# Value blocks computed with keys on partitions, in place of computed and transposed ones, in a fused embedding, attention and MLP kernel

**Profiler page.** How to read it: one execution, slowest core, us unless ns; L and a number is a source line. 1 busy time by engine, 2 the same in 40 slices (tenths; PEclk the granted TensorE clock), 3 DMA queues, 4 the chain that set the end, 5 groups by cost and what they waited for, 6 DMA issues and landing times.

```text
span 141.3 us, 3487 instructions
## 1 busy us (share of the span) xinstructions
PE 118.9 (84%) x1197; PEld 89.0 (63%) x1197; DVE 114.1 (81%) x442; ACT 87.7 (62%) x253; POOL 62.9 (44%) x101
## 2 busy tenths in 40 slices
PE   6999998899998999989999888987969969893100
PEld 6689897455676666657776767985324768792000
DVE  3057778769999888895999878989999978688891
ACT  4001224786558999988999949541999909800380
POOL 5011185102902549999795765009980006910000
PEclk9999999999999999999999999999999999999755
DMA  4999998000000000000000000000000000000057
GB/s 123 256 336 404 283 243 274 3 0 0 2 5 0 7 0 2 5 0 5 0 9 0 5 0 0 0 7 0 0 0 0 0 0 5 0 0 0 0 194 244
DMA packets 4468, 8.52 MB, mean 60 GB/s; under 512 B 507, under 2 KB 2651, under 8 KB 4452
## 3 DMA queue, kind: packets, MB, share of 16 engines
q1 hardware_dynamic: 4308, 7.73, 17.8%
q10 hardware_dynamic: 144, 0.59, 1.3%
HBM read 6.77 MB, written 1.55 MB: 59 GB/s over the span
## 4 chain that ended last, share of the span: by engine, by line
DVE 34%; PE 29%; ACT 16%; POOL 10%; issue 7%; ACTq 1%; POOLq 1%; DVEq 0%
DVE hmaxs L1291 8%; ACT arena_b L921 7%; PE PS L600 5%; POOL arena_b L486 4%; PE PS L684 3%; PE PS L586 3%; PE PS L855 3%; PE PS L677 3%; ACT arena_e L928 2%; POOL xln L493 2%; DVE arena_a L1131 2%; PE PS L670 2%; ACT arena_a L985 2%; DVE bn L1019 2%; DVE ymins L1335 2%
## 5 line engine op out<-in xcount | busy, mean ns | idle before, releaser
L921 ACT ACTIVATE arena_b<-arena_a,negmax 128x128 f32<-128x128 f32 x64 | 25.0, 396 | 1.9 <-DVE negmax L1131 1.7
L486 POOL TENSOR_TENSOR arena_b<-arena_b,rden 128x512 f32<-128x512 f32 x16 | 16.6, 1038 | 12.2 <-DVE rden L1143 12.0
L586 PE MATMUL PS<-ones 128*128 128x128 f32 x136 | 19.5, 298 | 1.4 <-POOL spread L434 1.1
L586 PEld LDWEIGHTS PS<-ones 128*128 128x128 f32 x136 | 17.9, 210 | 2.2 <-POOL spread L434 1.1
L1131 DVE CUSTOM_DVE_ANT_0 arena_a<-PS,arena_g 128x128 f32<-128x128 f32 x64 | 14.7, 285 | 3.7 <-PE PS L717 3.1
L985 ACT ACTIVATE arena_a<-PS,w_sb,gscale 128x512 f32<-128x512 f32 (+3 forms) x15 | 13.9, 1025 | 2.5 <-PE PS L825 2.5
L600 PE MATMUL PS<-wp_sb,arena_a 128*128 128x192 f32 (+1 forms) x84 | 15.2, 336 | 0.0
L600 PEld LDWEIGHTS PS<-wp_sb,arena_a 128*128 128x128 f32 (+1 forms) x84 | 12.8, 179 | 1.6 <-issue 1.1
L1291 DVE TENSOR_REDUCE hmaxs<-arena_a 128x1 f32<-128x1024 f32 (+5 forms) x9 | 13.4, 1540 | 0.1
L532 POOL TENSOR_SCALAR arena_h<-arena_c,xsc,xs 96x512 f16<-96x512 f32 (+1 forms) x5 | 10.3, 2073 | 6.9 <-DVE xs L1262 6.9
L882 ACT ACTIVATE std<-mv,eps_ln 128x1 f32<-128x1 f32 (+2 forms) x8 | 2.4, 295 | 17.3 <-DVE mv L1021 17.3
(11 more groups left out here) (210 smaller groups left out, 268.6 us busy)
## 6 DMA issues: line engine op xcount, KB each, us to landing
arena_a<-in_patches SPq DMA_DIRECT2D x6, 384.0 KB, 8.5
out<-arena_c SPq DMA_DIRECT2D x4, 288.0 KB, 2.3
w_sb<-in_w SPq DMA_DIRECT2D x1, 579.0 KB, 17.2
wp_sb<-in_wp ACTq DMA_DIRECT2D x1, 576.0 KB, 4.1
arena_f<-in_w SPq DMA_DIRECT2D x1, 576.0 KB, 13.2
arena_g<-in_w1t SPq DMA_DIRECT2D x1, 576.0 KB, 15.0
hid_sb<-in_hid SPq DMA_DIRECT2D x1, 545.5 KB, 8.8
arena_b<-in_ids SPq DMA_DIRECT2D x1, 385.0 KB, 11.6
```

What stands on the lines that cost most here:

```text
L486: pool.tensor_tensor(prob[:, i % 3, :, :], prob[:, i % 3, :, :], rden[:, i % 2, :].rearrange("p (n a) -> p n a", a=1).to_broadcast([128, 4 ...
L586: pe.matmul(PS[:, bank, 0:128], ones[:, :], ones[:, :], start=True, stop=True)
L921: act.activation(prob[:, i % 3, n, :], biased[:, i % 2, n, :], ACT.Exp, bias=negmax[:, i % 2, n:n + 1], scale=-1.0, accum_out=sums[:, i % ...
```

**Old kernel.**

| what | value |
|---|---|
| time, median of 2 runs | 143.05 us (142.62 to 143.48) |
| the profiled execution's own time | 143.15 us |
| its span in the profile | 141.3 us |
| mean granted clock | 0.969 |

**Computes.**

```python
xs = gelu(low_rank(fc1(layernorm(h))))                 # 96 channels
q, k, v = split(xs @ qkv_w.T + qkv_b)                  # 4 heads of 24
q = q * dh ** -0.5
logits = einsum('nhwd,nhawbd->nhwab', q, k[5x5 window]) + rpb[offsets]
out = einsum('nhwab,nhawbd->nhwd', softmax(logits), v[5x5 window])
h = h + fc2(out @ proj_w.T + proj_b)
h = h + ffn(layernorm(h))                              # 8-bit fake quantisation per row / tensor
```

**Patch.** v is no longer computed with channels on partitions. Each of 16 blocks of eight tokens, starting at tokens -2, 6, 14, ..., is made by a product whose stationary side is the hidden (or one-hot) columns of those tokens and whose moving side is the weights (or the table), so its keys lie on partitions at once. The block of an odd subtile spans two halves: GpSimd copies partitions 0 to 63 from the block after it and 64 to 127 from the block before it. k is laid out in groups of four tokens, even and odd groups apart, so that the score product can read a window in the same order, and the bias table has five patterns in place of three. `SPREAD` has 13 entries, ten of them ahead of the scores. The columns of `gt` and `onehot` that pad the first and last blocks are set to zero. The scaling of w2 (row maxima, rounding, diagonal) moves from ahead of the loop into it, some of it from GpSimd to DVE; two quarters of `positive_w1` move into the loop, and one `column_maximum` moves out of it.

```diff
-def key_start(b):
-    return min(max(sub_start(b) - WIN // 2, 0), T - KT_W)
+def window(b):
+    return min(b, SUBTILES - 2)
+def key_tokens(b):
+    first = SUB_W * window(b) - WIN // 2
+    low, high = list(range(first, first + SUB_W)), list(range(first + SUB_W, first + 2 * SUB_W))
+    return high + low if window(b) % 2 else low + high
...
+PATTERN_BLOCKS = (0, 2, 1, SUBTILES - 2, SUBTILES - 1)
...
-SPREAD = [("v", 0, "scalar", 0), ("k", 0, "scalar", 1), ("q", 0, "scalar", 2), ("v", 1, "scalar", 3), ("k", 1, "scalar", 0), ("q", 1, "scalar", 1),
-          ("v", 2, "vector", 2), ("v", 3, "scalar", 3), ("v", 4, "vector", 0), ("k", 2, "scalar", 1), ("k", 3, "vector", 2), ("k", 4, "scalar", 3),
-          ("q", 2, "vector", 0), ("q", 3, "scalar", 1), ("q", 4, "vector", 2),
-          ("t", 0, "scalar", 4), ("t", 1, "vector", 5), ("t", 2, "scalar", 6), ("t", 3, "vector", 7), ("t", 4, "scalar", 4), ("t", 5, "vector", 5),
-          ("t", 6, "vector", 6), ("t", 7, "vector", 7)]
-BEFORE_SCORES = 21
+K_TOKENS = [(2 * KT_W * 2 * p - WIN // 2, 2 * KT_W * 2 * (p + 1) - WIN // 2) for p in range(4)]
+SPREAD = [("q", 0, "scalar", 0), ("v", 0, "scalar", 1), ("k", 0, "scalar", 2), ("q", 1, "vector", 3), ("k", 1, "scalar", 0), ("v", 1, "vector", 1),
+          ("v", 2, "scalar", 2), ("k", 2, "scalar", 4), ("v", 3, "vector", 5), ("q", 2, "vector", 7),
+          ("q", 3, "vector", 6), ("q", 4, "vector", 5), ("k", 3, "vector", 7)]
+BEFORE_SCORES = 10
...
-        rpb_sb = view(arena_g, 0, [3, PAIRS, KEYS])
+        rpb_sb = view(arena_g, 0, [5, PAIRS, KEYS])
...
-        qt, kt, vt = (view(arena_a, PK * NPATCH * BATCH + BATCH * T * n, [T, BATCH]) for n in range(3))
+        qt = view(arena_a, PK * NPATCH * BATCH, [T, BATCH])
+        kt_at = PK * NPATCH * BATCH + BATCH * T
+        kt = view(arena_a, kt_at, [2, SUBTILES // 2, SUB_W * BATCH])
         vk = view(arena_b, 0, [SUBTILES, 128])
-        dest = {"q": qt, "k": kt, "v": vt}
...
+            if kind == "q":
+                a, b = PART_TOKENS[part]
+                return qt[:, a:b, :].rearrange("p t b -> p (t b)")
+            if kind == "k":
+                return kt[:, :, 4 * part:4 * part + 4, :].rearrange("p e m x -> p m e x")
+            return even_blocks(vk[:, 8 * part:8 * part + 8, :])
...
+        def even_blocks(blocks):
+            return blocks.rearrange("p (m e) d -> p m e d", e=2)[:, :, 0, :]
+        def window_keys(rows, b):
+            w = window(b)
+            half = SUBTILES // 2 * SUB_W * BATCH
+            start, step = (SUB_W * BATCH * (w + 1) // 2, half - SUB_W * BATCH) if w % 2 else (SUB_W * BATCH * w // 2, half)
+            return arena_a[rows, kt_at + start:kt_at + start + 2 * step].rearrange("p (e x) -> p e x", e=2)[:, :, 0:SUB_W * BATCH]
...
-            pool.wait_ge(embed_ready, NTILE)
-            pool.wait_ge(w2_step, 2)
-            for c in range(2):
+            for g in range(4):
+                n = 1 + SPREAD.index(next(item for item in SPREAD if item[0:2] == ("v", g)))
+                pool.wait_ge(spread_by_scalar if SPREAD[n - 1][2] == "scalar" else spread_by_vector, taken_by(SPREAD[n - 1][2], n))
+                first = 1 if g == 0 else 8 * g - 1
+                pool.tensor_copy(even_blocks(vk[0:64, first:8 * g + 7, :]), even_blocks(vk[0:64, first + 1:8 * g + 8, :])).then_inc(v_halved, 1)
+                pool.tensor_copy(even_blocks(vk[64:128, 8 * g + 1:8 * g + 9, :]) if g < 3 else even_blocks(vk[64:128, 25:31, :]),
+                                 even_blocks(vk[64:128, 8 * g:8 * g + 8, :]) if g < 3 else even_blocks(vk[64:128, 24:30, :])).then_inc(v_halved, 1)
+                pool.wait_ge(v_halved, 2 * g + 2)
+            def round_w2(c):
+                pool.wait_ge(w2_step, 2)
                 pool.tensor_scalar(w2h[:, c, :], w2_sb[:, c, :], w2inv[:, c:c + 1], HALFMAGIC, ALU.mult, ALU.add).then_inc(w2_ready, 1)
-            for c in range(2):
-                pool.tensor_scalar(w2diag[:, c, :], ident[0:HALF, 0:HALF], w2scale[:, c:c + 1], 0.0, ALU.mult, ALU.add).then_inc(w2_ready, 1)
-            pool.wait_ge(w2_ready, 2)
-            pool.tensor_scalar(w2q[:, :, :], w2h[:, :, :], -HALFMAGIC, 1.0, ALU.add, ALU.mult).then_inc(w2_ready, 1)
             def divide(i):
                 pool.wait_ge(rden_done, i + 1)
...
+                if 3 <= step <= 4:
+                    round_w2(step - 3)
...
-                if kind == "t":
-                    if part == 0:
-                        last_v = 1 + max(n for n, item in enumerate(SPREAD) if item[0] == "v")
-                        pe.wait_ge(spread_by_vector, taken_by("vector", last_v))
-                        pe.wait_ge(spread_by_scalar, taken_by("scalar", last_v))
-                        pe.wait_ge(g_done, 3)
-                        pe.wait_ge(table_done, 2)
+                if j == 0:
+                    pe.wait_ge(g_done, 2)
+                if j == 1:
+                    pe.wait_ge(g_done, 3)
+                    pe.wait_ge(setup, made["gt_pad"])
+                if j == 4:
+                    pe.wait_ge(table_done, 5)
+                    pe.wait_ge(onehot_step, 4)
+                cols = slice(128 * QKV[kind], 128 * (QKV[kind] + 1))
+                w = hid_sb[0:HID + 1, HS["qkv"]][:, cols]
+                if kind == "v":
                     for n in range(4):
-                        k0 = key_start(4 * part + n)
-                        keys = vt[:, k0:k0 + KT_W, :].rearrange("p t b -> p (t b)")
-                        mm = pe.transpose(PS[:, bank, 128 * n:128 * (n + 1)], keys, ident[:, :])
+                        t0 = KT_W * (4 * part + n) - WIN // 2
+                        to = PS[:, bank, 128 * n:128 * (n + 1)]
+                        if t0 < NPATCH:
+                            mm = pe.matmul(to, gt[:, ROWS + BATCH * t0:ROWS + BATCH * (t0 + KT_W)], w, start=True, stop=(t0 + KT_W <= NPATCH), skip_group_check=True)
+                        if t0 + KT_W > NPATCH:
+                            for p in range(3):
+                                mm = pe.matmul(to, onehot[:, t0:t0 + KT_W, :].rearrange("p t b -> p (t b)"), table[:, p, cols],
+                                               start=(p == 0 and t0 >= NPATCH), stop=(p == 2), skip_group_check=True)
                     mm.then_inc(spread_ready, 1)
                     return
-                w = hid_sb[0:HID + 1, HS["qkv"].start + 128 * QKV[kind]:HS["qkv"].start + 128 * (QKV[kind] + 1)]
-                if part < 2:
-                    if j == 0 or SPREAD[j - 1][1] < part:
-                        pe.wait_ge(g_done, 2 + part)
-                    mm = pe.matmul(PS[:, bank, 0:spread_cols(part)], w, gt[:, ROWS + BATCH * PART_TOKENS[part][0]:ROWS + BATCH * PART_TOKENS[part][1]], start=True, stop=True)
-                else:
-                    if SPREAD[j - 1][1] < 2:
-                        pe.wait_ge(table_done, 5)
-                        pe.wait_ge(onehot_step, 4)
-                    a, b = PART_TOKENS[part]
-                    for n in range(3):
-                        mm = pe.matmul(PS[:, bank, 0:spread_cols(part)], table[:, n, 128 * QKV[kind]:128 * (QKV[kind] + 1)], onehot[:, a:b, :],
-                                       start=(n == 0), stop=(n == 2))
+                a, b = PART_TOKENS[part] if kind == "q" else K_TOKENS[part]
+                split = min(max(a, NPATCH), b)
+                if a < split:
+                    mm = pe.matmul(PS[:, bank, 0:BATCH * (split - a)], w, gt[:, ROWS + BATCH * a:ROWS + BATCH * split], start=True, stop=True, skip_group_check=True)
+                if split < b:
+                    for p in range(3):
+                        mm = pe.matmul(PS[:, bank, BATCH * (split - a):BATCH * (b - a)], table[:, p, cols], onehot[:, split:b, :].rearrange("p t b -> p (t b)"),
+                                       start=(p == 0), stop=(p == 2), skip_group_check=True)
                 mm.then_inc(spread_ready, 1)
             for j in range(BEFORE_SCORES):
-            last_part = 1 + max(n for n, item in enumerate(SPREAD) if item[0] != "t")
-            pe.wait_ge(spread_by_vector, taken_by("vector", last_part))
-            pe.wait_ge(spread_by_scalar, taken_by("scalar", last_part))
+            last_low = 1 + max(n for n, item in enumerate(SPREAD) if item[3] < 4)
+            pe.wait_ge(spread_by_vector, taken_by("vector", last_low))
+            pe.wait_ge(spread_by_scalar, taken_by("scalar", last_low))
             pe.wait_ge(u_ready, 6 + NPT)
...
-                    t0, k0 = sub_start(2 * i + s), key_start(2 * i + s)
+                    t0 = sub_start(2 * i + s)
                     for h in range(HEADS):
                         rows = slice(HP * h, HP * h + DH)
                         mm = pe.matmul(scores_of(i, 2 * (h // 2) + s)[64 * (h % 2):64 * (h % 2 + 1)], qt[rows, t0:t0 + SUB_W, :].rearrange("p t b -> p (t b)"),
-                                       kt[rows, k0:k0 + KT_W, :].rearrange("p t b -> p (t b)"), start=True, stop=True, skip_group_check=True)
```

(111 more changed lines are left out.)

**Predicted.** TensorE was taken as the first limit ahead of the loop, then DVE, then GpSimd from tile 4's division. Gain 3.1 - 1.5 - 0.2 = 1.4 us, 143.05 to 141.6 us, range 140.0 to 143.0.

**Outcome.** Faster: a run takes 1.6% less time than it did.

The changed kernel takes 140.70 us (median of 11 runs, 140.16 to 141.07), the kernel before, run beside it, 142.74 us (10 runs, 142.36 to 143.48). The ratio is 0.9844, with an interval of 0.982 to 0.9869: 2.0 us less, 1.6%. The profiled execution has a span of 138.4 us, 2.9 us less than that of before. Ahead of it the change has only small memsets and 0.26 MB more to load (7.03 against 6.77 MB).

The account below looks back on a forecast made before the run.

Parts of the forecast that it names:

- The time to the first scores and the first bias: Ahead of the loop: first scores near 36.7 instead of 40.8 us; first bias near 38.5, 3.1 us earlier.
- What the loop takes back: Loop steps 1 to 5: about 3 us more DVE work, half hidden by idle slots; 1.6 us gain left at tile 4's division.
- The foretold sum: DVE's added evictions, maxima, scale, reciprocal and two quarters of positive w1 in loop steps 1 to 5: about 3 us more.
- the upper price given: Two quarters of positive w1 on DVE in loop steps 1 to 5: up to 1.0 us each.
- its half copies: GpSimd ahead of the first division: eight half copies, at most 1.04 us each by the full-width division, fit there.
- its two roundings: GpSimd in the loop: two roundings of w2, about 1 us each, just fit its gaps.
- The danger foretold: GpSimd copies and roundings slow DVE's SBUF passes and delay divisions; first loop steps lose over 3.1 us, kernel ends at 144.
- Rounding w2 off on DVE at the loop's ninth step: DVE at step 9 of the loop: rounding w2 off there costs some 0.2 us more.
- The sum: Whole kernel: 3.1 - 1.5 - 0.2 = 1.4 us gained, from 143.05 to about 141.6 us.

**Why the prediction came true, and where it was off.**

**What the time is made of.** The kernel went from 142.74 to 140.70 us, ratio 0.9844 (0.982 to 0.9869). The main cause is TensorE's time ahead of the tile loop. The scores start 4.06 us earlier after the first q/k/v product (7.48 against 11.54 us). Of these, 2.90 us are the 24 float32 transposes that stood ahead of them and fall away, because the values' blocks come out of their products with keys on partitions; 1.16 us are products (7.48 against 8.64 us), ten in place of fifteen ahead of the scores, as three of the thirteen now stand inside the loop. With 24 transposes (2.79 us) put back and nothing else, the kernel took 142.26 us: 1.56 of the 2.04 us gone. With the weight scaling alone moved into the loop, in the kernel that still transposes, it took 143.34 us, ratio 1.0034 (1.0006 to 1.0061), so the moves of other work do not carry the gain. The products that moved behind the scores were not put back by themselves; what they are worth is read from the trace alone.

**The time to the first scores and the first bias.** Foretold: scores 4.1 us earlier and the first bias 3.1 us earlier, since DVE must evict v3 and q2 and take a column maximum in between. Measured from the first product on: 4.06 and 3.33 us. Right, by summing columns at the rate of the old products. TensorE stayed at the full granted clock (1.00) throughout this stage in both kernels.

**What the loop takes back.** Foretold: about 3 us more work for DVE in the loop's steps 1 to 5, half of it hidden in idle time, so 1.5 us lost by the fifth tile's division. This step missed in size and in place. Measured: 3.33 us of gain at the first bias, 2.49 at the fifth division, so 0.84 us lost. The added operations (an eviction, a maximum, scale and reciprocal, two quarters of positive w1) last 2.8 us by their rows, but DVE's busy time from the first bias to the fifth division grew by only 1.85 us (11.75 against 9.90), as the records of neighbouring operations overlap; 1.0 us of that filled idle time, which went from 1.11 to 0.10 us.

All of the loss lies between the first and the third division (5.04 against 4.12 us), where DVE is busy for 4.97 of 5.04 us: two maxima as before, and one more eviction with the scale and reciprocal of w2. Putting the two row maxima of w2 with scale and reciprocal back ahead of the loop, where DVE had 2.7 us idle, shortened that stretch by 0.90 us and the kernel to 139.37 us (ratio 0.977, 0.9733 to 0.9807). From the third to the fifth division nothing was lost (4.32 against 4.34 us), though DVE got a column maximum and two quarters there: ScalarE is busy for the whole of that stretch in both kernels, so it could not be shorter, and DVE had had 1.08 us idle. The foretold sum is also not that of its terms. With the quarters at 1.0 us each, the upper price given, they add up to 3.9 us and not to 3 (0.65 for the eviction, 0.9 for the maximum, 0.33 for scale and reciprocal, 2.0). The quarters took 0.47 and 0.57 us; the row of 1.00 us had run beside a GpSimd operation.

**GpSimd.** Foretold: its half copies fit ahead of the first division and its two roundings just fit the gaps. Right: the copies took 0.5 to 0.7 us each (1.04 was the upper price) and left 1.68 us idle; with 1.3 us more of copies the kernel took 140.75 us. The roundings (0.90 us each) leave no room. Between the third and the fifth division GpSimd goes from one operation to the next with at most 0.10 us between them, and the chain that ended last runs through it there, where it ran through ScalarE before. The danger foretold, copies and roundings that slow DVE and delay the divisions, did not come: DVE's row maxima took 0.91 and 0.92 us beside a division, and 0.90 us each with GpSimd idle.

**Rounding w2 off on DVE at the loop's ninth step.** Foretold at 0.2 us; from the fifth division to the MLP's input the gain went from 2.49 to 2.43 us, so it and all else there cost under 0.1 us net.

**The sum.** 3.33 - 0.84 - 0.06 = 2.4 us in the pair of profiles, 2.0 us by the medians, 1.4 foretold. The time fell within the range, and the step that was off is the loss in the loop, 0.7 us too large. Of the 2.4 us the profiles lose 0.2 behind that point, down to 2.2 (span less the start of the first product: 109.9 against 112.1). This is the clock of the last four transposes, before and after:

```profile
130.42 0.72 PE PS L862 x4
...
127.29 0.91 PE PS L897 x4
```

The granted clock over them was 1.00 in the kernel before and 0.72 in this profile of the changed kernel. In the four kernels made from the changed one they took 0.71 us, so the lower clock does not belong to the change. What parts the 2.4 us at equal clock from the 2.0 us of the medians is open; the single runs of either kernel spread over 0.9 to 1.1 us.

**What to carry to other kernels.**

A product can put either of its operands' columns on partitions; where a transpose only turns a product's result, swap the operands instead, and count the columns, not the instructions. Work moved off a busy start is not free where it lands: look for the engine that is busy in the very stretch it goes to, and for idle time of the same engine where it came from (here the two w2 maxima with their scale and reciprocal fitted into idle time ahead of the loop and cost 0.9 us inside it). Take the duration of a row only after looking at what ran beside it, and do not add rows up as busy time where neighbouring records overlap.

**What the runs showed of the hardware.**

**A DVE operation beside GpSimd.** One DVE operation (float32, 128x288, both inputs from SBUF) took from 0.44 to 1.21 us. In the kernel before, its four quarters and GpSimd's operations beside them:

```profile
34.25 1.98 POOL L477 TENSOR_SCALAR arena_a<-arena_f,w2inv 96x768 f16<-96x768 f32 x2 [7.37 <-DVE w2inv L1094]
...
34.46 1.00 DVE L1115 SCALAR_TENSOR_TENSOR w_sb<-w_sb 128x288 f32<-128x288 f32 x1
...
35.87 0.67 DVE L1115 SCALAR_TENSOR_TENSOR w_sb<-w_sb 128x288 f32<-128x288 f32 x1
...
36.32 0.75 POOL L479 TENSOR_SCALAR w2diag<-ident,w2scale 96x96 f32<-96x96 f32 x2
...
36.96 0.44 DVE L1115 SCALAR_TENSOR_TENSOR w_sb<-w_sb 128x288 f32<-128x288 f32 x1
37.15 1.57 POOL L481 TENSOR_SCALAR arena_a<-arena_a 96x1536 bf16<-96x1536 f16 x1
...
37.83 1.21 DVE L1115 SCALAR_TENSOR_TENSOR w_sb<-w_sb 128x288 f32<-128x288 f32 x1
```

The one of 1.00 us began 0.2 us into the first of GpSimd's two roundings, the one of 1.21 us 0.7 us into the last GpSimd operation, and both ended 0.2 to 0.3 us after it (the first rounding's end is an estimate, half of the 1.98 us of two). The one of 0.67 us began when the second rounding had 0.4 us left and ended 0.3 us after it, and the one that began when GpSimd had about 0.1 us left took 0.44 us. In the changed kernel each quarter began beside a GpSimd operation that had under 0.3 us left, or none, and all four took 0.45 to 0.57 us. The Trainium skill, "SBUF — State Buffer", section "Who interferes with whom", says that a DVE instruction with two SBUF inputs contends with a GpSimd instruction that reads SBUF, that the shared ports are an exclusive lock, and that the order of issue decides who waits. The trace agrees: the long ones began inside a GpSimd operation and ended just behind it. The same section says that a DVE instruction with at most one SBUF input, outside the two-port modes, does not contend; the trace agrees: the row maxima with one SBUF input took 0.91 and 0.92 us beside a division and 0.90 us each with GpSimd idle.

**What a product costs.** Its price here is in its columns. The float32 products of the kernel before, 2352 columns in all (three times 400 and 384), took 4.11 us, 1.75 ns a column, and its bf16 ones, 11088 columns (nine times 1232), 4.85 us, 0.44 ns a column, 4.0 times less. Narrow products with weights of their own each cost little more: 18 bf16 products of 128 columns took 1.17 us, 0.51 ns a column, and four float32 blocks of 128 columns (eight instructions) 1.05 us, 2.05 ns a column. The Trainium skill, "FP8 and Floating Point Precision", section "TensorE Precision Notes", gives true FP32 as four passes through the array; the trace agrees with the 4.0. A float32 transpose of 128x128 took 0.12 us (24 in 2.79 us), about half of a float32 block of 128 columns (0.26 us).

**The clock.** The last four transposes of 128x128 float32 took 0.71 us where the granted clock was 1.00 (2.4 GHz), 0.89 us where it was 0.72 on the mean, and 1.22 us where it was 0.50 (1.2 GHz), the last in the kernel that still transposes and has its weight scaling moved. In each of these profiles TensorE had been idle for 2.24 us just before them.
